# Two extra 512-column products per group of sixteen narrow sums: the edge layer's last sums and the sums behind the message loop

## The chip, the cores and the metric

The kernel runs on one core of one Trainium2 chip. The metric is the device time of one execution in microseconds (us); the time before is the median of three runs, 36760.22 us (36759.47 to 36788.16).

## The reference, cut to what matters

Four graph layers with residuals and layer norms over 12500 nodes with 32 features, 212500 edges. The change touches the end of the second and a part of the fourth.

```python
# second layer (edge layer)
ef = jnp.concatenate([x[row], x[col]], axis=-1)
h = jax.nn.relu(batch_norm(ef @ W1 + b1, gamma1, beta1))
h = jax.nn.relu(batch_norm(h @ W2 + b2, gamma2, beta2))
out = jax.ops.segment_sum(h, row, num_segments=x.shape[0])
...
# fourth layer, six steps
for _ in range(STEPS):
    msg = jnp.einsum('ei,eio->eo', out[src], w_e)
    agg = jax.ops.segment_sum(msg, dst, num_segments=n_nodes) + conv_bias
    m = jax.nn.relu(agg)
    h = _gru_cell(m, h, gru_wih, gru_whh, gru_bih, gru_bhh)
    out = h
```

## The kernel before, in words

All segment sums are matrix products. The edges are sorted by bucket (100 buckets of 125 nodes) and cut into tiles of 128 edges; sixteen tiles are a group (`G = 16`), and 1760 tiles in 110 groups hold all edges (`NG = PG = 110`). For a tile, a 0/1 matrix `hit` (or `apart`) of 128 edges by 125 nodes is the stationary operand, and the 32 features of its 128 edges are the moving one: one narrow sum. In float32 every product is two passes on TensorE, each with its own weight load, so a group of narrow sums is 32 passes of 32 columns.

**The edge layer's last sums** are the phase `l1c` (lines 1579 to 1638). Five sets of buffers go round in a hardware loop. SyncE fetches `h` and `mt` (lines 1596, 1597) once TensorE has finished the sums that used the set. VectorE scales `h` (1614), makes the 0/1 matrices of the whole group in one comparison (`hit`, 1615) and adds the shift (1618); ScalarE applies relu (1604). TensorE waits for `hits` and `relued`, then makes sixteen narrow sums (line 1634) into `p_acc`, 7 banks of PSUM, at a column read from a register. After the loop VectorE copies `p_acc` to `ACC` (line 1620).

**The message phase** `l3m` (lines 1876 to 2176) runs six times, in a loop over `STEPS`. Its main loop takes 104 groups of edges (`TG`): per tile two 512-column products (line 2066, `hid` times `en2`) give the edge's 32x32 matrix, VectorE, GpSimd and ScalarE multiply and reduce it, and TensorE makes the narrow sums of an older tile (`sum_up`, line 2082) into `p_sum`. The sums go by destination, in 110 groups (`PG`), so the last six groups are left when the messages are all there. TensorE's part of that tail is the loop `pe.Fori(TG // 2, PG // 2)`, at line 2106: three turns of two groups, each group sixteen calls of `sum_up(..., tail=True)`. Beside it VectorE builds the 0/1 matrices (`find`, line 2126), four for each sem `found`, waiting until the sums that used them are made, and adds `p_sum` to the node sums (`add`, line 2118) once a group's sixteen sums are made; ScalarE clears `p_sum` (line 2014). The end of the phase is a barrier of all engines, and then phase `l3g`, the gated update, begins with a transpose (line 2205).

Three other phases are spoken of in the prediction. `order_src` and `order_dst` (lines 395 on) run 512-column products with 101 rows (line 506). `l0` (line 941 on) has per group sixteen narrow sums (line 1069), then four products of 512 columns with 128 rows (line 807), so eight passes in a row, then four transposes (line 798). `l1u` (line 1551 on), just ahead of `l1c`, makes two products with `ones` as the stationary operand and 512 moving columns (line 1560).

Of the kernel before, what the change touches and what calls it, by code (L numbers as in the profile page):

```python
# [22 lines left out]
P = 128  # L23
# [10 lines left out]
G = 16  # L34
# [23 lines left out]
def build(nc, a, out):  # L58
# [6 lines left out]
    class Phase(ExitStack):  # L65
# [6 lines left out]
        def sb(self, name, shape, dt=F32):  # L72
            return self.enter_context(nc.sbuf_tensor(f"{self.tag}_{name}", shape, dt))
# [37 lines left out]
    with top:  # L111
# [4 lines left out]
        ones = sb("ones", [P, P])  # L116
# [481 lines left out]
        en2 = sb("en2", [EH, D * D])  # L598
# [980 lines left out]
        with Phase("l1c") as ph:  # L1579
            SETS = NBUF  # L1580
            mt = [ph.sb(f"mt{r}", [P, G, SR]) for r in range(SETS)]
            h = [ph.sb(f"h{r}", [P, GD]) for r in range(SETS)]
            hit = [ph.sb(f"hit{r}", [P, G, LO]) for r in range(SETS)]
            p_acc = ph.ps("p_acc", [P, -(-W // 512) * 512])
            in_ = [ph.sem(f"in_{r}") for r in range(SETS)]
            hits, moved, relued, summed, cleared, begun = (ph.sem(n) for n in ("hits", "moved", "relued", "summed", "cleared", "begun"))
            with nc.Block() as block:
                @block.sync
                def _(sp):
                    with sp.Fori(0, NG // SETS) as i:  # L1590
                        for r in range(SETS):
                            g = i * SETS + r

                            sp.wait_ge(summed, g + 1)
                            sp.sem_inc(begun, 1)
                            sp.dma_start(h[r][:, :], edge_h2[:, bass.ds(g * GD, GD)]).then_inc(in_[r], 16)
                            sp.dma_start(mt[r][:, :, :], by_src[:, bass.ds(g * G, G), :]).then_inc(in_[r], 16)

                @block.scalar
                def _(act):  # L1600
                    with act.Fori(0, NG // SETS) as i:
                        for r in range(SETS):
                            act.wait_ge(moved, i * SETS + (r + 1))
                            act.activation(h[r][:, :], h[r][:, :], ACT.Relu).then_inc(relued, 1)

                @block.vector
                def _(dve):
                    wide, spread = [P, G, D], [P, G, LO]
                    dve.memset(p_acc[:, :], 0.0).then_inc(cleared, 1)
                    with dve.Fori(0, NG // SETS) as i:  # L1610
                        for r in range(SETS):
                            dve.wait_ge(in_[r], i * 32 + 32)
                            v = h[r][:, :].rearrange("p (t f) -> p t f", f=D)
                            dve.tensor_tensor(v, v, scale2[:, None, :].broadcast_to(wide), ALU.mult)
                            dve.tensor_tensor(hit[r][:, :, :], iota_lo[:, None, :].broadcast_to(spread),
                                              mt[r][:, :, 1:2].broadcast_to(spread), ALU.is_equal).then_inc(hits, 1)
                            dve.drain()
                            dve.tensor_tensor(v, v, shift2[:, None, :].broadcast_to(wide), ALU.add).then_inc(moved, 1)
                    dve.wait_ge(summed, NG + SETS)
                    dve.tensor_copy(ACC[:, :], p_acc[0:LO, 0:W])  # L1620

                @block.tensor
                def _(pe):
                    pe.sem_inc(summed, SETS)
                    pe.wait_ge(cleared, 1)
                    with pe.Fori(0, NG // SETS) as i:
                        for r in range(SETS):
                            g = i * SETS + r
                            pe.load(row_regs, off_s[0:1, bass.ds(g * G, G)])
                            pe.wait_ge(hits, g + 1)  # L1630
                            pe.wait_ge(relued, g + 1)
                            for j in range(G):
                                at = pe.snap(row_regs[j], min_val=0, max_val=W - D)
                                ins = pe.matmul(p_acc[0:LO, bass.ds(at, D)], hit[r][:, j, :],
                                                h[r][:, j * D:(j + 1) * D], start=False, stop=True,
                                                skip_group_check=True)
                            ins.then_inc(summed, 1)
            ph.end()

        def residual(tag, y):  # L1640
# [232 lines left out]
        with nc.Fori(0, STEPS) as step:  # L1873


            with Phase("l3m") as ph:
# [11 lines left out]
                rest = [ph.sb(f"rest{r}", [P, REST]) for r in range(RING)]  # L1888
                p_w = [ph.ps(f"p_w{s}", [P, HD]) for s in range(2)]
                p_sum = [ph.ps(f"p_sum{s}", [P, G * D]) for s in range(2)]  # L1890
                meta_in = [ph.sem(f"meta_in{s}") for s in range(2)]
                lo_in = [ph.sem(f"lo_in{s}") for s in range(2)]
                hid_in = [ph.sem(f"hid_in{s}") for s in range(2)]
# [18 lines left out]
                with nc.Block() as block:  # L1912
# [146 lines left out]
                    @block.tensor  # L2059
                    def _(pe):  # L2060
                        def matrices(i, s, j):
                            t = (i * 2 + s) * G + j

                            pe.wait_ge(used, t + 1)
                            for c in range(2):
                                ins = pe.matmul(p_w[j % 2][:, c * 512:(c + 1) * 512], hid[s][:, j * P:(j + 1) * P],  # L2066
                                                en2[:, c * 512:(c + 1) * 512], start=True, stop=True)
                            ins.then_inc(mats, 1)

                        def sum_up(i, s, j, tail=False):  # L2070
                            g = i * 2 + s
                            if j == 0:
                                pe.load(slot_regs, slot_d[0:1, bass.ds(g * G, G)])
                                pe.load(row_regs, window_d[0:1, bass.ds(g * G, G)])
                                pe.wait_ge(found if tail else hits, g * 4 + 4)

                                pe.wait_ge(joined, (TG * PARTS if tail else g * PARTS + PARTS) + JOINED)

                                pe.wait_ge(cleared, g + 1)
                            at = pe.snap(row_regs[j], min_val=0, max_val=(G - 1) * D)  # L2080
                            of = pe.snap(slot_regs[j], min_val=0, max_val=(RB * G - 1) * D)
                            pe.matmul(p_sum[s][0:LO, bass.ds(at, D)], apart[s][:, j, :], slots[:, bass.ds(of, D)],  # L2082
                                      start=False, stop=True, skip_group_check=True).then_inc(summed, 1)

                        def group(i, s, older=True, newer=True):
                            pe.wait_ge(hid_in[s], i * 16 + 16)
                            for j in range(G):
                                matrices(i, s, j)
                                if j >= LATER:
                                    if newer:  # L2090
                                        sum_up(i + (s - 1), 1 - s, j - LATER)
                                elif older:
                                    sum_up(i - 1, s, G - LATER + j)

                        pe.sem_inc(summed, SUMMED)
                        pe.sem_inc(mats, MATS)
                        group(0, 0, older=False, newer=False)
                        group(0, 1, older=False)
                        with pe.Fori(1, TG // 2) as i:
                            group(i, 0)  # L2100
                            group(i, 1)
                        for j in range(G - LATER, G):
                            sum_up(TG // 2 - 1, 0, j)
                        for j in range(G):
                            sum_up(TG // 2 - 1, 1, j)
                        with pe.Fori(TG // 2, PG // 2) as i:
                            for s in range(2):
                                for j in range(G):
                                    sum_up(i, s, j, tail=True)

                    @block.vector
                    def _(dve):
# [222 lines left out]
```

## Time and profile before

| | |
|---|---|
| median of three runs | 36760.22 us |
| the profiled execution, its own time | 36759.45 us |
| its span, first to last instruction | 36757.7 us |
| mean granted TensorE clock | 0.807 of full speed |
| TensorE busy (matmul) | 27737.6 us, 75% |
| VectorE busy | 25860.5 us, 70% |
| GpSimd busy | 28300.5 us, 77% |
| ScalarE busy | 12358.7 us, 34% |

PE is a matmul and PEld a weight load on TensorE; DVE is VectorE, ACT ScalarE, POOL GpSimd, SP SyncE, and a trailing q marks the engine's sequencer. [...]

### The profile page before, as it was taken

How to read it: one execution, taken by the hardware profiler on the slowest of the kernel's cores; microseconds unless marked ns; L12 is line 12 of the kernel's file. 1: busy time of each engine (PE TensorE's matmuls, PEld its weight loads, DVE VectorE, ACT ScalarE, POOL GpSimd, SP SyncE). 2: the span in 40 equal slices, each digit the busy share in tenths (PEclk: the TensorE clock that was granted, in tenths of full speed). 3: DMA queues.
4: the chain of work that ended last, by engine and by line, in shares of the span. 5: the costliest groups of instructions: out<-in, count | busy, mean ns of one | idle time of the engine just before them, and what ended most of it. 6: DMA issues, size and time to landing. Idle time of an engine off the chain costs nothing. (4 is left out here: it accounts for less than half of the span.)

```text
span 36757.7 us, 442832 instructions
## 1 busy us (share of the span) xinstructions
PE 27737.6 (75%) x91956; PEld 15930.9 (43%) x91957; DVE 25860.5 (70%) x34107; ACT 12358.7 (34%) x38546; POOL 28300.5 (77%) x30158
## 2 busy tenths in 40 slices
PE   6333346655583333499999999999999999999999
PEld 5000014445583333344444444444444444444444
DVE  8444432222451121399999999999999999999998
ACT  0000001111200000155555555555555555555554
POOL 1776777767507767699979997999799979988997
PEclk8555556655655555599999999999999999999999
DMA  0221012221310000111111111111111111111111
GB/s 19 48 47 29 23 39 82 81 33 27 84 41 14 14 14 14 23 49 49 49 45 49 49 49 45 49 49 49 45 49 49 49 45 49 49 45 48 49 49 44
DMA packets 1452401, 1590.59 MB, mean 43 GB/s; under 512 B 953756, under 2 KB 1115535, under 8 KB 1346959
## 3 DMA queue, kind: packets, MB, share of 16 engines
q1 hardware_dynamic: 743720, 1056.16, 9.1%
q0 software_dynamic: 645120, 473.02, 7.4%
q10 hardware_dynamic: 63360, 59.50, 0.6%
q14 instruction: 169, 1.38, 0.0%
q8 instruction: 32, 0.52, 0.0%
HBM read 1342.34 MB, written 246.33 MB: 43 GB/s over the span
## 5 line engine op out<-in xcount | busy, mean ns | idle before, releaser
L2066 PE MATMUL l3m_p_w<-en,l3m_hid 128*128 128x512 f32 x39936 | 19534.1, 617 | 177.2 <-DVE l3m_prod L2147 101.1
L2136 DVE TENSOR_REDUCE l3m_xg<-l3m_prod 128x32 f32<-128x1056 f32 x9984 | 12423.2, 1244 | 0.3
L1957 POOL DMA_INDIRECT l3m_xg<-wide_table,l3m_mt x9984 | 9783.8, 980 | 2452.9 <-issue 1549.9
L2147 DVE TENSOR_TENSOR l3m_prod<-l3m_p_w,l3m_xg 128x704 f32<-128x704 f32 x9984 | 8827.0, 884 | 542.0 <-ACT l3m_rest L2010 541.9
L1966 POOL TENSOR_TENSOR l3m_prod<-l3m_rest,l3m_xg 128x320 f32<-128x320 f32 x9984 | 8741.6, 876 | 366.6 <-ACT l3m_rest L2010 192.5
L2066 PEld LDWEIGHTS l3m_p_w<-en,l3m_hid 128*128 128x128 f32 x39936 | 6785.0, 189 | 5141.0 <-issue 4795.3
L2010 ACT COPY l3m_rest<-l3m_p_w 128x320 f32<-128x320 f32 x9984 | 4254.7, 426 | 9434.1 <-PE l3m_p_w L2066 8033.8
L2082 PEld LDWEIGHTS l3m_p_sum<-room,l3m_apart 128*125 128x125 f32 x21120 | 3936.3, 197 | 5586.1 <-issue 5586.1
L1996 ACT ACTIVATE l3m_apart<-iota_lo,l3m_lo 128x125 f32<-128x125 f32 x9984 | 3998.6, 401 | 0.0
L2082 PE MATMUL l3m_p_sum<-room,l3m_apart 128*125 x21120 | 3318.9, 246 | 644.6 <-issue 619.9
L893 POOL DMA_INDIRECT l2a_rows<-table,l2a_mt x1664 | 1575.9, 947 | 1619.3 <-DMA l2a_mt<-dst_meta 1112.6
L2020 ACT COPY l3m_prod<-l3m_xg 128x32 f32<-128x32 f32 x9984 | 2510.2, 251 | 0.0
L1254 POOL DMA_INDIRECT l1a_xg<-table,l1a_mt x1760 | 1684.9, 957 | 658.8 <-issue 658.8
L1010 POOL DMA_INDIRECT l_xg<-table,l_mt x1760 | 1674.1, 951 | 594.6 <-issue 536.0
L531 POOL DMA_INDIRECT by_dst<-order_src_rec,order_src_idx x1664 | 1631.2, 980 | 594.3 <-issue 505.8
L893 POOL DMA_INDIRECT l2b_rows<-table,l2b_mt x1664 | 1575.9, 947 | 657.0 <-issue 506.7
L531 POOL DMA_INDIRECT by_src<-order_dst_rec,order_dst_idx x1664 | 1627.6, 978 | 585.2 <-issue 506.9
L506 PE MATMUL order_dst_p_pos<-order_dst_count,band 101*128 101x512 f32 x832 | 823.7, 1140 | 1385.3 <-DVE order_dst_count L479 1385.3
L927 PE MATMUL l2a_p_acc<-l2a_rows,l2a_hit 128*125 x3520 | 759.6, 396 | 1450.0 <-SPq L860 1450.0
L927 PE MATMUL l2b_p_acc<-l2b_rows,l2b_hit 128*125 x3520 | 759.6, 396 | 1420.1 <-SPq L860 1420.1
L506 PE MATMUL order_src_p_pos<-order_src_count,band 101*128 101x512 f32 x832 | 823.7, 1141 | 1322.7 <-DVE order_src_count L479 1322.7
L2001 ACT ACTIVATE l3m_apart<-l3m_apart,ones 128x500 f32<-128x500 f32 x2496 | 1777.8, 712 | 81.2
(378 smaller groups left out, 19850.9 us busy)
## 6 DMA issues: line engine op xcount, KB each, us to landing
l3m_hid<-hid_t SPq DMA_DIRECT2D x624, 1024.0 KB
l3m_xg<-wide_table,l3m_mt POOLq DMA_INDIRECT x9984
hid_t<-l_hid SPq DMA_DIRECT2D x110, 1024.0 KB, 4.0
order_src_bk<-dst_bucket SPq DMA_DIRECT2D x52, 808.0 KB
order_dst_bk<-src_bucket SPq DMA_DIRECT2D x52, 808.0 KB
l_rec<-by_dst SPq DMA_DIRECT2D x110, 272.0 KB, 2.8
l_xg<-table,l_mt POOLq DMA_INDIRECT x1760
l1a_xg<-table,l1a_mt POOLq DMA_INDIRECT x1760, 2.4
```

Of the source, the lines that this page charges most:

```text
L531: pool.indirect_dma_start(rows, bass.IndirectOffsetOnAxis(ap=idx[s][:, t:t + 1], axis=0), rec[s][:, t, :], None).then_inc(sent[s], 16)
L893: pool.indirect_dma_start(rows[:, s * G + j, :], None, tab[:, :], bass.IndirectOffsetOnAxis(ap=mt[s][:, j, 0:1].bitcast(I32), axis=0)).the ...
L1957: pool.indirect_dma_start(xg[s][:, j, 0:2 * D], None, wide_table[:, :], bass.IndirectOffsetOnAxis(ap=mt[s][:, j, 0:1].bitcast(I32), axis=0 ...
L1966: pool.tensor_tensor(prod[j % RING][:, OWN:D, 0:D], o_i(rest[j % RING][:, :]), state_of(s, j, D - OWN), ALU.mult).then_inc(pooled, 1)
L1996: act.activation(apart[s][:, j, :], iota_lo[:, :], ACT.Abs, scale=-1.0, bias=lo[s][:, j:j + 1]).then_inc(distances, 1)
L2001: act.activation(quarter, quarter, ACT.Relu, scale=-1.0, bias=ones[:, 0:1]).then_inc(hits, 1)
L2010: act.copy(rest[j % RING][:, :], p_w[j % 2][:, OWN * D:HD]).then_inc(copied, 1)
L2020: act.copy(prod[j % RING][:, :, D:D + 1], xg[s][:, j, D:2 * D, None]).then_inc(biased, 1)
L2066: ins = pe.matmul(p_w[j % 2][:, c * 512:(c + 1) * 512], hid[s][:, j * P:(j + 1) * P], en2[:, c * 512:(c + 1) * 512], start=True, stop=True)
L2082: pe.matmul(p_sum[s][0:LO, bass.ds(at, D)], apart[s][:, j, :], slots[:, bass.ds(of, D)], start=False, stop=True, skip_group_check=True).th ...
L2136: dve.tensor_reduce(xg[s][:, j, 2 * D:3 * D], prod[j % RING][:, :, :], AX, ALU.add).then_inc(msgs, 1)
L2147: dve.tensor_tensor(prod[j % RING][:, 0:OWN, 0:D], o_i(p_w[j % 2][:, 0:OWN * D]), state_of(s, j, OWN), ALU.mult).then_inc(used, 1)
```

## The change

`l1c` and `l3m` get a PSUM bank `p_warm` that nobody reads. In `l1c` TensorE makes a product of `ones` (128x128) with the first 512 columns of `en2` (128 rows) after the ninth and after the sixteenth narrow sum of each of the 110 groups, the second of them behind the sum that signals `summed`. In the loop behind the message loop it makes the same product after the eighth and the sixteenth narrow sum of each of the six groups, in each of the six steps. Neither product waits for a semaphore or signals one.

```diff
@@ l1c @@
             p_acc = ph.ps("p_acc", [P, -(-W // 512) * 512])
+            p_warm = ph.ps("p_warm", [P, 512])
...
                                 ins = pe.matmul(p_acc[0:LO, bass.ds(at, D)], hit[r][:, j, :],
                                                 h[r][:, j * D:(j + 1) * D], start=False, stop=True,
                                                 skip_group_check=True)
+                                if j == G // 2:
+                                    pe.matmul(p_warm[:, :], ones[:, :], en2[:, 0:512], start=True, stop=True)
                             ins.then_inc(summed, 1)
+                            pe.matmul(p_warm[:, :], ones[:, :], en2[:, 0:512], start=True, stop=True)
@@ l3m @@
                 p_sum = [ph.ps(f"p_sum{s}", [P, G * D]) for s in range(2)]
+                p_warm = ph.ps("p_warm", [P, 512])
...
                             for s in range(2):
                                 for j in range(G):
                                     sum_up(i, s, j, tail=True)
+                                    if j % 8 == 7:
+                                        pe.matmul(p_warm[:, :], ones[:, :], en2[:, 0:512], start=True, stop=True)
```

## Rows read from the trace of the kernel before

**Rows 1.** The page: busy time of the engines, and the clock in 40 slices.

```profile
PE 27737.6 (75%) x91956; PEld 15930.9 (43%) x91957; DVE 25860.5 (70%) x34107; ACT 12358.7 (34%) x38546; POOL 28300.5 (77%) x30158
...
PEclk8555556655655555599999999999999999999999
```

**Rows 2.** Busy by stretch: start:end, length, busy (instructions) by engine, PEclk, DMA share, GB/s.

```profile
10140.00:10880.00 740.00, 738.81 (x3519) 738.68 (x3518) 384.55 (x327) 68.62 (x109) 0.00 (x0) 0.50 0.16 42
...
740.00:5200.00 4460.00, 1647.44 (x1664) 415.76 (x1664) 1989.58 (x2531) 76.55 (x285) 3258.74 (x3328) 0.50 0.15 35
...
5250.00:7250.00 2000.00, 1289.88 (x4394) 945.09 (x4394) 534.13 (x1898) 372.63 (x596) 1514.82 (x1593) 0.66 0.28 82
```

**Rows 3.** Groups of instructions by shape, in 10120 to 10900 us (phase l1c).

```profile
L1634 PE MATMUL l1c_p_acc<-l1c_h,l1c_hit 128*125 128x32 f32 x3520 | 739.4, 396 | 13.4 <-ACT l1c_h L1604 13.4
...
L1615 DVE TENSOR_TENSOR l1c_hit<-iota_lo,l1c_mt 128x2000 f32<-128x2000 f32 x110 | 245.8, 2235 | 0.0
L1618 DVE TENSOR_TENSOR l1c_h<-l1c_h,shift 128x512 f32<-128x512 f32 x110 | 76.1, 692 | 12.5 <-issue 4.4
...
L1620 DVE COPY acc_room<-l1c_p_acc 125x3200 f32<-125x3200 f32 x1 | 3.5, 3492 | 26.8 <-PE l1c_p_acc L1634 26.8
```

**Rows 4.** Waits in the same stretch: total us, times, longest.

```profile
DVE l1c_h L1614 <- DMA l1c_mt<-by_src: 316.2, 103, 4.4
```

**Rows 5.** Timeline around the first step's tail: start us, length us, engine, instructions.

```profile
18861.38 1.93 PEld L2082 LDWEIGHTS l3m_p_sum<-room,l3m_apart 128*125 128x125 f32 x17 [0.24 <-issue]
...
18867.55 47.24 PE L2082 MATMUL l3m_p_sum<-room,l3m_apart 128*125 x224 [4.12 <-ACT room L2026]
...
18894.67 0.87 DVE L2126 TENSOR_SCALAR l3m_apart<-iota_lo,l3m_lo 128x125 f32<-128x125 f32 x4 [0.81 <-PE l3m_p_sum L2082]
...
18914.93 0.69 DVE L2118 TENSOR_TENSOR acc_room<-acc_room,l3m_p_sum 125x512 f32 x1 [6.02 <-PE l3m_p_sum L2082]
...
18920.44 0.65 PE L2205 MATMUL l3g_p_t<-ident,acc_room 125*128 125x125 f32 x2 [5.64 <-PEq L85]
```

**Rows 6.** Busy by stretch: the tail of the first and of the sixth step.

```profile
18867.50:18914.50 47.00, 46.95 (x224) 46.95 (x224) 23.95 (x100) 3.54 (x6) 0.00 (x0) 0.50 0.01 1
...
36600.00:36647.00 47.00, 46.68 (x223) 46.55 (x222) 23.50 (x98) 3.54 (x6) 0.00 (x0) 0.50 0.01 1
```

**Rows 7.** Timeline of phase l0: two blocks of wide passes, and weight loads in a third.

```profile
5577.90 4.94 PE L807 MATMUL l_p_e<-l_attr_t,en 128*128 128x512 f32 x8
...
5618.95 0.34 PEld L807 LDWEIGHTS l_p_e<-l_attr_t,en 128*128 128x128 f32 x1 [0.52 <-issue]
5619.80 0.34 PEld L807 LDWEIGHTS l_p_e<-l_attr_t,en 128*128 128x128 f32 x1 [0.52 <-issue]
...
5621.89 0.19 PEld L807 LDWEIGHTS l_p_e<-l_attr_t,en 128*128 128x128 f32 x1 [0.24 <-issue]
5622.32 0.19 PEld L807 LDWEIGHTS l_p_e<-l_attr_t,en 128*128 128x128 f32 x1 [0.24 <-issue]
...
6683.87 6.61 PE L807 MATMUL l_p_e<-l_attr_t,en 128*128 128x512 f32 x8
```

**Rows 8.** Busy by stretch and granted clock inside two of those blocks.

```profile
5580.20:5580.40 0.20, 0.20 (x1) 0.00 (x0) 0.20 (x2) 0.20 (x1) 0.20 (x1) 0.50 0.59 82
5580.40:5580.60 0.20, 0.20 (x2) 0.08 (x1) 0.20 (x2) 0.20 (x1) 0.20 (x1) 0.91 0.02 0
...
6688.60:6689.80 1.20, 1.20 (x2) 0.36 (x2) 0.35 (x2) 0.42 (x1) 0.94 (x1) 0.51 0.12 16
```

**Rows 9.** Timeline of phase order_src: the pairs of passes with 101 rows.

```profile
1213.24 0.50 PEld L506 LDWEIGHTS order_src_p_pos<-order_src_count,band 101*128 101x128 f32 x2 [1.47 <-DVE order_src_count L479]
1215.21 0.50 PEld L506 LDWEIGHTS order_src_p_pos<-order_src_count,band 101*128 101x128 f32 x2 [1.47 <-DVE order_src_count L479]
```

**Rows 10.** Timeline of phase l1u: the two products with ones as weights.

```profile
10122.27 2.04 PE L1560 MATMUL l1u_p_a<-sums,ones 128*128 128x512 f32 x2 [5.65 <-PEq L85]
10124.10 1.91 PE L1560 MATMUL l1u_p_a<-squares,ones 128*128 128x512 f32 x2
```

## The prediction

> **What bounds the kernel now.** I read the page first. TensorE is busy 75% of the span, VectorE 70%, GpSimd 77% [rows 1]: no engine bounds the whole, so what matters is who sets the pace in the two places that the change touches. The same rows have the clock: in the first 17 of the 40 slices it is between 0.5 and 0.8 most of the time, from there on near full speed. The slices are 919 us wide, too coarse for the two places, so I asked for busy time by stretch.
>
> [...] VectorE's comparison takes 2.235 us and its two 512-column operations 0.692 us each, 3.62 us per group [rows 3]; it stands 316.2 us waiting for fetches, which SyncE only issues when TensorE has freed a set [rows 4]. TensorE is the bound, and behind its last sum only the copy of 3.492 us depends on it.
>
> The loop behind the message loop looks the same. Sixteen narrow sums that still belong to the code before it and the 96 of the loop, 224 passes, run from 18867.55 without a gap, 47.24 us [rows 5], 0.210 us per pass, at clock 0.50. TensorE is busy in 46.95 of 47 us in the first step and 46.68 of 47 in the sixth [rows 6]; I read the four between, and they are alike. VectorE waits there for TensorE (0.81 us before a quarter of the 0/1 matrices, 6.02 us before the last `add`) [rows 5].
>
> **The price of an added pass.** A 512-column float32 product is two passes. In `l0` the weight loads of such passes come 0.85 us apart while the clock is low (5618.95, 5619.80) and 0.43 us apart once it is high (5621.89, 5622.32) [rows 7], and each next load lies beside the running pass. [...] So a product costs 2 x 0.853 = 1.707 us slow and 0.853 us fast, in a stream where TensorE has no gap. The same product with `ones` as weights, in `l1u`, has starts 10124.10 - 10122.27 = 1.83 us apart, its first load standing alone [rows 10]. The upper bound for a product is 1.707 plus one more load that stands alone, 0.21 us: 1.92 us. The lower bound is that the pass also hides a load that now stands alone, 1.707 - 0.21 = 1.50 us. I take 1.707, since the block in `l0` follows narrow sums just as here.
>
> **Does the clock rise?** Everything hangs on this. What the rows show TensorE doing before a rise, at the same kinds of pass:
> - Narrow sums alone keep it busy all the time and the clock stays low for 740 us [rows 2].
> - In `l0`, eight wide passes in a row follow narrow ones. I read these blocks over the whole phase. The quickest rise is of this kind: block from 5577.90, clock 0.50 up to 5580.40 and up within the next 0.2 us [rows 7, 8], so after some 2.5 us of nothing but wide passes. Another block began at 6683.87 and the clock was still low until almost 6689.8, nearly 6 us [rows 7, 8]. None rose earlier than 2.5 us. The mean clock of the phase is 0.66 [rows 2].
> - In `order_src` and `order_dst` a pair of 512-column passes comes every 1.97 us (1213.24, 1215.21) [rows 9], wide passes for 1.707 / 1.97 = 87% of the time in blocks of eight such pairs, and the clock is 0.50 for all 4460 us [rows 2]. These have 101 rows instead of 128, so they are weaker evidence, but they are far denser than what is added here.
>
> The new stream has blocks of two wide passes, 1.707 us, between 14 to 18 narrow ones (2.94 to 3.78 us): wide passes for 34% of the time. It never has 2.5 us of them in a row. It is denser than narrow sums alone, but it lies well on the low side of every rise that I could read. I take it that the clock stays at 0.50 in both places.
>
> [...]
>
> **The sum.**
> - `l1c`: 110 groups x 2 products. Nothing covers them: TensorE is the bound, and each product holds up the narrow sums behind it. The very last follows the signal of the last sum and lies beside VectorE's copy of 3.492 us [rows 3]. So 219 x 1.707 = +373.8 us. VectorE, ScalarE and the fetches need 3.62 us or less of a group that becomes 10.13 us; they wait longer, all for TensorE.
> - Tail: six groups x 2 = 12 products a step. The last one starts beside the last `add`, 0.69 us from 18914.93 [rows 5], and would end near 18914.6 + 1.9 = 18916.5, 0.9 us after the `add`. The barrier takes the later of the two, so it costs about 1.0 us. 11 x 1.707 + 1.0 = 19.8 us a step, x 6 = +118.7 us. `find`, `add` and ScalarE's clearing keep their work and get more slack; nothing waits for the added product but TensorE's own next instruction, and at the end the barrier.
> - The extra bank costs nothing that a row shows: no engine reads it, and consecutive products into it follow one another on TensorE in order. The message loop itself and `l3g` are not changed. A rise or fall elsewhere may fall a little earlier or later against the work, which I bound by 15 us in all, either way.
>
> Sum +492.5 us. Against the profiled execution's own 36759.45 us that is 37252 us; the median of the runs is 0.8 us above it, so 37253 us, 1.34% slower. At the bounds of the product (1.50 and 1.92 us, 291 of them or so on the path) the sum moves by -60 and +62 us.
>
> **The rivals.**
> 1. *The clock rises in both places, faster than before.* The decisive point is one: whether pairs of wide passes every eight narrow sums are enough from the low level. [...] Against it: the three readings above. Price: at the high clock, narrow passes take (1.93 - 0.19) / 16 = 0.109 us each, from the 17 loads just ahead of the first tail [rows 5]; a group is 32 x 0.109 + 4 x 0.427 = 5.20 us, still above VectorE's 3.62. `l1c`: 110 x 5.20 = 572, against 739.4: -167. Tail: 6 x 5.20 = 31.2, against 192 x 0.210 = 40.3: -9.1 a step, -55. In sum -222: 36538 us. Chance 0.05.
> 2. *It rises in one place alone.* In `l1c` only (there is more time for it, one rise would do if it then held): -167 + 119 = -48, 36712 us, within the bound of no change. In the tail only: +374 - 55, 37079 us. Chances 0.02 and 0.01.
> 3. *The change does not cost what it says*, the products being hidden or dropped: 36760 us. For it: nothing reads the bank. Against it: no gap of TensorE in either place could hold them [rows 2, 6]. Chance 0.02.
>
> **How the numbers follow.** The forecast has 0.90. About 0.2%, some 73 us, is what a measurement of this kernel can tell from no change. Faster: rival 1, 0.05. Same: rival 2 in `l1c` and rival 3, 0.04. Slower: forecast and the tail-only case, 0.91. The predicted time is the forecast's. The range takes the bounds of a product's cost on both sides, 37192 to 37315; the other cases hold less than 2 in 10 and stay outside.
>
> **What the changed kernel's profile would show.** In `l1c`: the stretch is some 1113 us long instead of 739, TensorE busy all of it, PEclk 0.50, a new group of 440 passes of 128x512 with weight loads 0.85 us apart in pairs, the narrow passes unchanged at 0.210. VectorE's wait for the fetches grows by about 3.4 us a group. In the tail: PEclk 0.50 until `l3g`, `add` every 10.1 us instead of 6.7, 72 products over the six steps, `l3g` beginning 19.8 us later in its step. I am wrong if PEclk in either stretch reads 1.00: then the narrow loads come 0.11 us apart and the time is below that of before. I am wrong in a size, not the mechanism, if the clock is 0.50 and a group in `l1c` takes other than 10.13 us.

## The result, and the profile after

The changed kernel takes 37270.07 us (median of four runs, 37267.67 to 37272.03) against 36759.85 us: a ratio of 1.0137, 95% interval 1.0121 to 1.0153. It is slower, inside the predicted range, 17 us above the predicted 37253. Its profiled execution has a span of 37270.2 us, 512.5 us more than before.

From the page of the changed kernel, the lines that answer to [rows 1], and one of the DMA queues:

```profile
PE 28241.2 (76%) x92540; PEld 16129.4 (43%) x92541; DVE 25855.0 (69%) x34107; ACT 12351.1 (33%) x38546; POOL 28285.4 (76%) x30158
...
PEclk8555556655655555599999999999999999999999
...
q8 instruction: 78, 1.28, 0.0%
```

TensorE is busy 504 us more, and the line of the granted clock (PEclk, in tenths of full speed) is the same digit by digit, though its slices are 932 us long now. Nothing in it rose. Keep the last line in mind (packets, then MB): in the kernel before it reads 32 and 0.52.

Busy time by stretch of the changed kernel, to be read beside [rows 2] and [rows 6]: `l1c`, the tail of the first step, the tail of the sixth. Columns as there, PEclk third from the end.

```profile
10140.00:11250.00 1110.00, 1110.00 (x3941) 884.03 (x3942) 383.17 (x326) 68.61 (x109) 0.00 (x0) 0.50 0.11 28
...
19243.00:19309.00 66.00, 65.70 (x246) 54.33 (x246) 24.19 (x102) 3.62 (x7) 0.00 (x0) 0.50 0.01 1
...
37092.00:37158.00 66.00, 65.65 (x245) 54.28 (x246) 24.23 (x102) 3.67 (x7) 0.00 (x0) 0.50 0.01 1
```

TensorE has no gap in `l1c` (1110.00 of 1110 us busy) and next to none in the tails (65.70 and 65.65 of 66 us), and the granted clock is 0.50 of full speed in all three. The 110 pairs of products in `l1c` are there, and nobody's work shrank or grew but TensorE's. The groups by shape of the same stretch, against [rows 3]:

```profile
L1635 PE MATMUL l1c_p_acc<-l1c_h,l1c_hit 128*125 128x32 f32 x3520 | 750.2, 388 | 13.4 <-ACT l1c_h L1605 13.4
L1641 PE MATMUL l1c_p_warm<-en,ones 128*128 128x512 f32 x220 | 226.2, 1132 | 0.0
L1639 PE MATMUL l1c_p_warm<-en,ones 128*128 128x512 f32 x220 | 226.2, 1131 | 0.0
```

440 passes of 128x512, none of them after an idle moment (0.0). The busy times of these groups are not their cost: the three add up to 1202.6 us in a stretch of 1110, and in the timeline below the record of the first pair ends at 10159.76, 0.21 us after the start of the narrow sum behind it. The cost is read from starts, in TensorE's timeline of one group:

```profile
10157.70 2.06 PE L1641 MATMUL l1c_p_warm<-en,ones 128*128 128x512 f32 x2
10159.55 3.83 PE L1635 MATMUL l1c_p_acc<-l1c_h,l1c_hit 128*125 128x32 f32 x18
10163.19 2.06 PE L1639 MATMUL l1c_p_warm<-en,ones 128*128 128x512 f32 x2
10165.04 2.99 PE L1635 MATMUL l1c_p_acc<-l1c_h,l1c_hit 128*125 128x32 f32 x14
10167.85 2.06 PE L1641 MATMUL l1c_p_warm<-en,ones 128*128 128x512 f32 x2
```

From one L1641 to the next is 10167.85 - 10157.70 = 10.15 us, a group. From the first to the last narrow sum, `l1c` was 739.0 us (10139.4 to 10878.4) and is now 1114.2 (10139.1 to 11253.3): +375.2 us, over 219 products 1.713 us each. What VectorE has left over goes where the prediction said, into the wait for a fetch, which was 316.2 us in [rows 4]:

```profile
DVE l1c_h L1615 <- DMA l1c_mt<-by_src: 674.1, 104, 6.7
```

The end of the first step's tail in the changed kernel, against [rows 5]:

```profile
19305.98 3.41 PE L2087 MATMUL l3m_p_sum<-room,l3m_apart 128*125 x16
19309.21 2.06 PE L2116 MATMUL l3m_p_warm<-en,ones 128*128 128x512 f32 x2
19309.52 0.69 DVE L2125 TENSOR_TENSOR acc_room<-acc_room,l3m_p_sum 125x512 f32 x1 [9.45 <-PE l3m_p_sum L2087]
...
19316.05 0.65 PE L2212 MATMUL l3g_p_t<-ident,acc_room 125*128 125x125 f32 x2 [4.79 <-PEq L85]
```

The last product starts just ahead of the last `add` and outlasts it. The tail's narrow sums take 65.69 us instead of 46.85, and from the last of them to `l3g`'s first product it is 6.76 us instead of 5.74 (7.06 instead of 6.04 in the first step): 19.9 us a step, +119.2 us over six.

Together 375.2 + 119.2 = 494.4 us, where the prediction has 492.5. That leaves 512.5 - 494.4 = 18 us that no predicted term holds. The boundaries of the phases in the two traces show where they are: between the steps. From `l3g`'s last product to the next step's first message product it was 13.2, 13.0, 13.0, 13.1 and 13.2 us, and is 16.7, 15.9, 17.9, 18.7 and 16.1: some 20 us more in the five gaps. The message loops themselves are 3413.5 to 3413.9 us in both kernels. Such a gap in the kernel before:

```profile
18980.42 0.45 PE L1830 MATMUL l3g_sp_b<-en2b,state_t 128*125 128x128 f32 x2 [0.47 <-DVE room L1835]
...
18988.42 0.36 SPq L1919 DMA_DIRECT2D l3m_mt<-dst_meta  x1
18988.92 0.35 SPq L1929 DMA_DIRECT2D l3m_hid<-hid_t  x1
...
18993.80 2.93 PE L2066 MATMUL l3m_p_w<-en,l3m_hid 128*128 128x512 f32 x3 [12.93 <-DMA l3m_hid<-hid_t]
```

and the same gap in the changed kernel:

```profile
19376.34 0.45 PE L1834 MATMUL l3g_sp_b<-en2b,state_t 128*125 128x128 f32 x2 [0.48 <-DVE room L1839]
...
19384.11 0.36 SPq L1924 DMA_DIRECT2D l3m_mt<-dst_meta  x1
19388.03 0.35 SPq L1934 DMA_DIRECT2D l3m_hid<-hid_t  x1
...
19393.21 3.78 PE L2071 MATMUL l3m_p_w<-en,l3m_hid 128*128 128x512 f32 x4 [16.41 <-DMA l3m_hid<-hid_t]
```

TensorE waits for `hid` in both, but SyncE issues that fetch 3.92 us behind the first one here, and 0.50 us before. In the code SyncE issues it once `mats` has been raised, which is among the first things TensorE does in the phase: so it is TensorE that comes late, with nothing to wait for. The `q8 instruction` queue says what it may be late for. In the kernel before it moves nothing after 18958 us, the end of the first step; in the changed one it moves nine packets in every turn of the step loop from there on. A packet is 1.28 MB / 78 = 16 KB. The view of DMA queues in this gap, of the changed kernel:

```profile
q8 instruction: 2, 0.03, 0.9%
```

The same view of the kernel before has no such line. Is it the longer tail of the phase itself that brings this about, or the 40 instructions more in `l1c`, a phase that had ended thousands of us before? That became the second question of the experiments.

### The profile page after: what moved, and what is told of

It is laid out like the page before. It is cut to its first block and busy times, and to the rows that moved or that the text cites. A ratio compares the mean times of both kernels' runs of the same rounds, so it can differ in the third digit from the quotient of the medians.

```text
span 37270.2 us, 444000 instructions
## 1 busy us (share of the span) xinstructions
PE 28241.2 (76%) x92540; PEld 16129.4 (43%) x92541; DVE 25855.0 (69%) x34107; ACT 12351.1 (33%) x38546; POOL 28285.4 (76%) x30158
## 3 DMA queue, kind: packets, MB, share of 16 engines
q8 instruction: 78, 1.28, 0.0%
```

## The experiments

**On the clock**, the theory: from 0.50 a pair of wide passes cannot lift it and costs 1.71 us. The rival: the order of the filler is of no account, and only its amount counts. **On the 18 us**, the theory at first: TensorE's instructions are fetched anew in each step because the tail's own code grew. The rival: the added code of `l1c` does it, by moving the step loop to another place in TensorE's program. Most kernels here ran once, beside one run of the kernel before, and differences are against that run: 36758.31 us for the two halves of the change, the four in a row and the start in `l1c`; 36756.12 for the longer program, the start for the tail, both starts and 384 columns; 36754.49 for 256 columns and the first kernel with drains. The last two kernels ran five times each. Runs of the kernel before lie between 36750 and 36768 us, one at 36788, so a difference of some 20 us counts only with the trace beside it.

**The change in `l1c` alone.** The diff of the change without its `l3m` part.

> The change in l1c alone; the loop behind the message loop is as before. Theory (clock stays low, every product costs two passes of 0.853 us with nothing to hide them): l1c longer by 219 x 1.71 = 375 us, PEclk 0.50 in it, execution near 37135 us. Second theory, for the 20 us that the changed kernel has beyond the sum (its gaps from the end of l3g to the next message loop are 15.9 to 18.7 us, before 13.0 to 13.2): that comes of TensorE's longer program in the step loop, which is fetched anew in each step. Then here the gaps are 13.1 us and the instruction queue q8 has 32 packets as before. Rival: the 20 us come of l1c or of where the clock's changes fall; then the gaps are longer here too and the time is near 37155 us.

37152.54 us, +394.2. `l1c` takes the same 1114.2 us, and the gaps between steps are 17.0, 19.0, 16.9, 18.1 and 16.2 us though no line of the step is changed (87.2 us in sum instead of 65.5). The stretch of `l1c`, and the queue's line of the page:

```profile
10137.00:11251.00 1114.00, 1114.00 (x3957) 887.51 (x3958) 383.90 (x326) 68.60 (x109) 0.00 (x0) 0.50 0.10 28
```

```profile
q8 instruction: 78, 1.28, 0.0%
```

So the theory on the 18 us falls, and its rival holds: the longer gap comes with `l1c`'s part of the change.

**The change in the tail alone.** The diff of the change without its `l1c` part.

> The change in the loop behind the message loop alone. Theory: 65.7 us instead of 46.85 us for the tail of each step, 1.0 us at its end, so 6 x 19.9 = +119 us, PEclk 0.50; and with the second theory (TensorE's step loop no longer stays in its instruction store) gaps of 16 to 18 us between steps and some 78 packets on q8 instead of 32, +20 us more: execution near 36898 us. Rival to the second: gaps of 13.1 us, 36878 us.

36878.64 us, +120.3, which is the tail's 119.2 and nothing else. Tails are 65.69 us, the gaps 12.3 to 13.1, and the queue is back at its old count:

```profile
q8 instruction: 32, 0.52, 0.0%
```

The two halves add up: 394.2 + 120.3 = 514.5 us, against 512.5 for both. They do not interact.

**Longer program, no work.** Ten products of two columns ahead of `l1c`'s loop, in the kernel before: as many instructions more as the change puts into `l1c`, and next to no time.

```diff
                     pe.sem_inc(summed, SETS)
+                    for _ in range(10):
+                        pe.matmul(p_warm[:, 0:2], ones[:, :], ones[:, 0:2], start=True, stop=True)
                     pe.wait_ge(cleared, 1)
```

> Before, with ten narrow products (2 columns) at the start of l1c, in the 7 us in which TensorE waits for the first group: 40 more instructions of TensorE ahead of the step loop, as many as e1 has, and nothing that costs time where it stands. Theory (e1's extra 18 us are instruction fetches of TensorE, because the step loop lies 40 instructions later in its program): gaps of 16 to 19 us between steps, q8 with about 78 packets instead of 32, execution 36774 to 36780 us. Rival (the fetches come of the wide products or of the later start of the loop): gaps of 13.1 us, 32 packets, 36759 us.

36774.99 us, +18.9. `l1c` keeps its 739.0 us, the gaps are 17.0, 16.6, 16.4, 19.1 and 16.4 (20 us more in sum), and the queue's line is that of the change:

```profile
q8 instruction: 78, 1.28, 0.0%
```

That is the missing term by itself. It needs no wide product and no later start of the step loop, only instructions added to TensorE's program.

**Both products in a row.** The same two products of a group, but together behind the sixteenth sum, in `l1c` alone: four wide passes in a row instead of two.

```diff
-                                if j == G // 2:
-                                    pe.matmul(p_warm[:, :], ones[:, :], en2[:, 0:512], start=True, stop=True)
                             ins.then_inc(summed, 1)
-                            pe.matmul(p_warm[:, :], ones[:, :], en2[:, 0:512], start=True, stop=True)
+                            for _ in range(2):
+                                pe.matmul(p_warm[:, :], ones[:, :], en2[:, 0:512], start=True, stop=True)
```

> As e1, but both products of a group stand together behind the sixteenth narrow sum: the same passes, four wide ones in a row (3.41 us) between 32 narrow ones, instead of two and two. Theory (a rise needs over 2.5 us of nothing but wide passes ahead of it, as in every rise read in l0): now the clock rises in some of the groups, and falls again in the narrow stretch, so PEclk in l1c lies between 0.55 and 0.8 and the stage is shorter than in e1, 900 to 1080 us instead of 1115. Rival (what matters is the share of wide passes, 34% in both, or narrow sums keep the clock low whatever stands between): PEclk 0.50 and 1115 us, execution 37135 us.

36985.11 us; `l1c` takes 946.2 us for the same passes, inside the forecast. Stretches of `l1c`: the whole, then a narrow block, a wide one, a narrow one, and 20 us a little later.

```profile
10141.00:11087.00 946.00, 946.00 (x3955) 737.15 (x3955) 384.02 (x326) 68.61 (x109) 0.00 (x0) 0.59 0.12 33
...
10151.00:10154.40 3.40, 3.40 (x32) 3.22 (x30) 3.31 (x4) 0.63 (x1) 0.00 (x0) 0.99 0.02 5
10154.60:10157.80 3.20, 3.20 (x6) 1.57 (x6) 3.10 (x3) 0.63 (x1) 0.00 (x0) 0.50 0.35 92
10158.00:10161.20 3.20, 3.20 (x31) 3.12 (x29) 3.00 (x4) 0.63 (x1) 0.00 (x0) 1.00 0.00 0
...
10196.00:10216.00 20.00, 20.00 (x73) 15.86 (x72) 7.68 (x7) 1.89 (x3) 0.00 (x0) 0.50 0.11 30
```

Where the clock goes up, it does so at the end of four wide passes, and it goes down at the end of the narrow ones: there the narrow passes run fast, and the wide ones, which are only filler, run slow. This happens in 52 of the 110 groups, which then take 6.96 us. The others stay at 0.50 throughout and take 10.14 us, as in the change, so the mean is 0.59. Four in a row sometimes raise what two and two never did here, and in no group did the high clock outlast the 32 narrow passes.

**A start, then the change's own products.** The change in `l1c` alone, and seven more products in a row ahead of the loop.

```diff
                     pe.sem_inc(summed, SETS)
+                    for _ in range(7):
+                        pe.matmul(p_warm[:, :], ones[:, :], en2[:, 0:512], start=True, stop=True)
                     pe.wait_ge(cleared, 1)
```

> As e1, with seven products (14 wide passes) in a row ahead of l1c's loop, in the 7 us in which TensorE waits for the first group. Theory: the clock is up when the sums begin. What is open is whether pairs of products in each group then hold it. If they hold it: 5.2 us a group, l1c 572 us instead of 739, PEclk 1.00, execution near 36593 us, faster than both kernels. If they do not: the clock falls within the first groups and the stage is as in e1, execution 37130 to 37140 us. I hold the first for the likelier (0.6): l1b stays at 1.00 with TensorE busy some 70% of the time with passes of 128 columns.

36611.17 us: 147 us faster than before, 541 faster than the same kernel without the seven. `l1c` takes 572.7 us, as far from 739.0 as the first rival's price says (110 x 5.20 = 572). The stretch of `l1c` in this kernel:

```profile
10146.00:10718.00 572.00, 572.00 (x3953) 466.82 (x3953) 383.34 (x326) 68.64 (x109) 0.00 (x0) 1.00 0.20 54
```

and TensorE's timeline at its start:

```profile
10137.42 8.15 PE L1627 MATMUL l1c_p_warm<-en,ones 128*128 128x512 f32 x14 [5.28 <-PEq L85]
10145.53 2.15 PE L1637 MATMUL l1c_p_acc<-l1c_h,l1c_hit 128*125 128x32 f32 x18
10147.51 1.10 PE L1641 MATMUL l1c_p_warm<-en,ones 128*128 128x512 f32 x2
10148.46 1.61 PE L1637 MATMUL l1c_p_acc<-l1c_h,l1c_hit 128*125 128x32 f32 x14
```

14 passes in a row bring the clock up, and the pairs that could not raise it in 1110 us keep it at 1.00 for 572 us. What was missing in the change was a beginning. The forecast's 36593 lacks the 18 us of the fetches: the gaps are 16.4 to 16.9 us here, and `q8` has 78 packets.

**How little holds it.** The same kernel with the groups' products cut to 384 and to 256 columns; the seven at the start stay whole.

```diff
-                                    pe.matmul(p_warm[:, :], ones[:, :], en2[:, 0:512], start=True, stop=True)
+                                    pe.matmul(p_warm[:, 0:384], ones[:, :], en2[:, 0:384], start=True, stop=True)
...
-                            pe.matmul(p_warm[:, :], ones[:, :], en2[:, 0:512], start=True, stop=True)
+                            pe.matmul(p_warm[:, 0:384], ones[:, :], en2[:, 0:384], start=True, stop=True)
```

> As e4, the products of the groups with 384 columns instead of 512 (the start's with 512). Theory open: if the narrower products still hold the clock, a group takes 32 x 0.109 + 4 x 0.320 = 4.8 us, l1c 525 us, execution 36563 us. If they do not, the clock falls early in the stage and stays low: 32 x 0.210 + 4 x 0.64 = 9.3 us a group, l1c 1021 us, near 37060 us. Between the two, if it falls late or only in some runs. I hold both for alike.

> As e9, with 256 columns in the products of the groups. Theory (there is a width below which the products no longer hold the clock; e4 and e9 lie above it, narrow sums alone below): if 256 still holds it, a group takes 32 x 0.109 + 4 x 0.213 = 4.35 us, l1c 478 us, execution near 36503 us. If not, the clock falls in the first groups and a group takes 32 x 0.210 + 4 x 0.427 = 8.4 us: l1c 927 us, execution near 36950 us. I hold the fall for likelier (0.6), since the wide passes are then only a fifth of the time.

With 384 columns 36551.70 us, `l1c` 526.0 us at 1.00. With 256 columns 36955.08 us in its one run, `l1c` 923.6 us: the price of a clock that holds and the price of one that falls, each as worked out. Stretches of the latter:

```profile
10136.00:10142.00 6.00, 6.00 (x40) 4.63 (x38) 5.53 (x6) 1.26 (x2) 0.00 (x0) 1.00 0.11 39
...
10142.00:11061.00 919.00, 919.00 (x3922) 879.58 (x3922) 379.72 (x323) 67.97 (x108) 0.00 (x0) 0.50 0.12 34
```

After the seven products the clock is up, and in the first group it falls and never comes back. One size smaller, and the same device costs 201 us instead of saving 204. Widths between 256 and 384 were not tried, nor the start without any products in the groups.

**A start for the tail.** The change in the tail alone, four products in the wait of 4.12 us ahead of the tail [rows 5], and pairs in the group between them too.

```diff
+                        for _ in range(4):
+                            pe.matmul(p_warm[:, :], ones[:, :], en2[:, 0:512], start=True, stop=True)
                         for j in range(G):
                             sum_up(TG // 2 - 1, 1, j)
+                            if j % 8 == 7:
+                                pe.matmul(p_warm[:, :], ones[:, :], en2[:, 0:512], start=True, stop=True)
```

> As e2, with four products in TensorE's 4.1 us wait ahead of the tail, and the pair of products also in the last group before the loop. Theory (the added pairs hold the high clock but cannot raise it, as e1 and e4 show for l1c): PEclk 1.00 through the tail, 224 narrow passes at 0.109 us and 13 products at 0.853 us, 35.5 us instead of 46.85 from the first sum of the tail to the last, 0.2 us at its end: 6 x -11.2 = -67 us, execution near 36691 us. Rival (the 0.7 us left of the wait lets the clock fall): as e2 plus 6 x 3.4 us, near 36900 us. The gaps between steps stay at 13 us if the 24 instructions added in the loop do not carry it over the same edge as in e1; if they do, +18 us in either case.

36837.96 us: some 40 us better than the tail alone, and still 82 slower than before. Neither number was hit. The first step's tail by stretch, its start and its rest:

```profile
18869.20:18887.00 17.80, 16.43 (x108) 12.52 (x108) 14.29 (x65) 1.77 (x3) 0.00 (x0) 1.00 0.02 2
18888.00:18925.00 37.00, 37.00 (x135) 29.76 (x135) 8.73 (x35) 1.18 (x2) 0.00 (x0) 0.50 0.00 0
```

and the timeline where it turned:

```profile
18880.90 1.93 PE L2083 MATMUL l3m_p_sum<-room,l3m_apart 128*125 x16 [0.21 <-DVE l3m_apart L2133]
...
18883.28 3.20 DVE L2133 TENSOR_SCALAR l3m_apart<-iota_lo,l3m_lo 128x125 f32<-128x125 f32 x16 [1.78 <-DMA l3m_lo<-pair_lo]
...
18887.02 2.82 PE L2083 MATMUL l3m_p_sum<-room,l3m_apart 128*125 x16 [0.65 <-DVE l3m_apart L2133]
```

High at first, but now TensorE is the faster one. The groups at the high clock take 5.7 to 6.1 us instead of 5.20, because VectorE makes the 0/1 matrices in 3.20 us after a wait of 1.78 us for `lo`, and adds `p_sum` in 0.69 us. TensorE is idle for 1.4 of the 17.8 us, its longest wait, 0.65 us, stands at the end of them, and 0.8 us behind it the clock falls. Five tails took 55.3 to 56.1 us and fell 18 to 19 us after their first sum. The second step's took 67.3: there the clock fell after 2.0 us, and ahead of it stood only the wait of 0.61 us that every tail has in this kernel. So that the wait of 0.65 us made it fall is not shown; what decides, is open.

The run also bears on the second question. Its 40 added instructions all lie inside the step loop and none ahead of it, and the gaps are 12.2, 16.6, 16.2, 13.0 and 16.6 us: three of the five turns fetched the loop's instructions anew, about 10 of the 82 us.

```profile
q8 instruction: 60, 0.98, 0.0%
```

**Both starts together.** The last two edits in one kernel.

> The change in both places, each with the clock brought up first: e4 and e6 together. Theory: the two parts add up, e4's -147 us and -67 us, the gaps of 16 to 17 us already in e4's: execution near 36544 us. Rival: if the bridge fails in the tail, 36611 + 140 = 36750 us.

36693.02 us: `l1c` 572.6 us at 1.00, tails 56.2, 55.4, 56.1, 66.9, 54.1 and 66.9 us (in the two long ones the clock fell after 2.4 us), `q8` 78. The tail's part costs more than it gives even so: against the kernel with the start in `l1c` alone it is 82 us slower. So the kernels below leave the tail alone.

**Putting the fetches back.** The 384-column kernel, and 196 `drain` instructions for TensorE in the phase `l2f`, where it has nothing else to do, so that the step loop moves on through the program.

```diff
+                    if tag == "l2f":
+                        @block.tensor
+                        def _(pe):
+                            for _ in range(196):
+                                pe.drain()
```

> [...] Theory (what decides is where the step loop lies against the pieces of 16 KB, not how long the program is): gaps between steps back to 13.1 us, q8 near 33 packets, execution 18 us below e9, 36534 us, plus at most 5 us where the drains outlast VectorE's work. Rival (a longer program ahead of the loop is always fetched anew): gaps of 16 to 18 us, 36552 us or more.

The gaps are 13.0 to 13.2 us again, and the queue's line:

```profile
q8 instruction: 33, 0.54, 0.0%
```

Still more instructions ahead of the loop, and the fetches are gone: so a longer program ahead of it is not the cause as such. The packets are 78 with 40 and with 68 instructions more ahead of the loop and 33 with 264 more, so what counts is where the loop lies; its own length counts too, as the 60 packets with 40 more inside it show. The time is 36568.86 us, though, no lower than without the drains. They outlast VectorE's work in `l2f` by 3.6 us, and stages that the edit does not touch took longer in this execution: TensorE reached `l1u` 16.9 us later than in the 384-column run, and `l2a` and `l2b` took 4.3 and 4.5 us more. One execution cannot say more, so the last two kernels ran in five rounds beside each other: the 384-column kernel again, and one with the drains split over two such phases, 98 each, where they fit beside VectorE.

```diff
+                    @block.tensor
+                    def _(pe):
+                        for _ in range(98):
+                            pe.drain()
```

> The same as e9, timed. Theory: 36552 us, 0.55% faster than before; e12 is 18 us below it, the price of the fetches.

> As e11, the 196 drains split over the two phases l2e and l2f, 98 each, so that they should lie wholly beside VectorE's 10 us there. Theory: l1c 526 us instead of 739 (the start of seven products, then pairs of 384 columns that hold the high clock), 6 us of the start beyond TensorE's wait at most, and no fetches in the steps: 36534 us, 0.6% faster than before, in every run. Rival (the high clock is held in some runs only, as in e6's tail): single runs near 36740 or 37000 us.

The 384-column kernel: median 36558.19 us (36547.55 to 36567.54), 0.9947 of the kernel before, interval 0.9933 to 0.9961. With the drains: 36540.86 us (36536.38 to 36554.21), 0.9941, interval 0.9927 to 0.9954, beside 36756.97 us of the kernel before. The second is 17 us below the first, near the 18.9 us that the ten small products cost, though the two intervals overlap; the gaps of its trace are 12.0 to 13.2 us, against 15.9 to 16.5. Its `l1c`, and its queue:

```profile
10150.00:10665.00 515.00, 514.58 (x3871) 457.02 (x3869) 384.35 (x327) 69.24 (x110) 0.00 (x0) 1.00 0.22 60
```

```profile
q8 instruction: 33, 0.54, 0.0%
```

It beats both kernels: 216 us below the one before, and 729 below the changed one, which was timed at another time.

## Why the prediction was right, point by point

- **What bounds the two places.** TensorE without a gap in both: right. In `l1c` it is 1110.00 of 1110 us busy where it was 738.81 of 740 [rows 2], and VectorE's wait for fetches grew from 316.2 to 674.1 us at no cost.
- **The clock stays at 0.50.** Right, in `l1c` and in all six tails. The argument was read from rows, by how many wide passes come in a row before a rise. The run with four in a row shows that this order matters: the same passes, otherwise ordered, took 946.2 instead of 1114.2 us. It rose in only 52 of 110 groups, though. TensorE was busy for 1110.00 of 1110 us at 0.50 without a rise, and 14 wide passes in a row ahead of the same loop brought the clock to 1.00.
- **The price of a product.** 1.707 us was taken, 1.713 measured. The 0.853 and 0.427 us of a pass are finer than the prediction's rows, which tell 0.85 and 0.43; the run with a start in `l1c` shows 0.853 at the low clock (weight loads at 10138.41 and, three passes on, at 10140.97) and 0.428 at the high one (10141.98 and, six on, 10144.55). The 0.21 us for a load that stands alone was the author's estimate, and no run shows it as such; in its place the product of `l1u` behind an idle TensorE took 1.83 us, 0.12 more than one in a stream. `l1c` +373.8 predicted, +375.2 measured; the tail with its overhang +118.7 predicted, +119.2 measured. The bounds of 1.50 and 1.92 us were far wider than this term needed.
- **"A rise or fall elsewhere ... which I bound by 15 us in all".** This is the step that was off. The clock line of the page is as before digit by digit, but a term of 18 to 20 us was missing: TensorE's instructions, fetched anew in each turn of the step loop. It was priced at nothing, since nothing in the message phase was thought to be changed but the tail. The profile of before could not have shown it, but the page had the counter in which it would appear, `q8 instruction: 32` (78 in the changed kernel).
- **Rival 1.** Its condition was not met; it had been given a chance of 0.05. Its price for `l1c`, 572 us, was met by the 572.7 us of the run with a start. Its price for the tail, 5.20 us a group, was wrong: the bound of VectorE's 3.62 us per group in `l1c` was carried over to a place where VectorE also waits for `lo`, and the groups at the high clock came to 5.7 to 6.1 us. That is still below the 6.72 us of a group without filler at the low clock (32 passes of 0.210), so by these two numbers filler in the tail would gain at most some 1 us a group, and only if the clock stayed up to the end, which it did in no tail of either run.
- **Rivals 2 and 3.** Neither was met: both places stayed at 0.50, and the products were neither hidden nor dropped, as all 440 passes of `l1c` and 144 of the tails are in the trace and cost 1.713 us a pair.
- **What was not thought of.** The prediction asked if the pairs would raise the clock, and touched on keeping it up only in an aside of rival 2 ("one rise would do if it then held"). They are two questions, and the answers differ.

## What to carry to other kernels

In this kernel filler for TensorE's clock was two devices: a run of wide passes in a row that brought it up (14 of them, to 1.00), and sparser ones that kept it up (a product of 512 or of 384 columns about every eight narrow sums). With only the second it was paid for at the slow rate, 1.713 us a product at 0.50, and gave nothing; with both, but pairs of 256 columns, the kernel was 201 us slower than with neither (one run). So read the granted clock at the beginning of the loop, not the mean. Look first whether TensorE would still be the bound at the high clock; in the tail it was not (5.7 to 6.1 us a group instead of 5.20), the start gained some 40 us of the 120 that the filler cost, and the clock did not stay up. And after any edit compare the packets of the instruction queues: here they grew from 32 to 78, and a loop thousands of us behind the edit took 18 to 20 us more for its place in the program.

## What the runs showed of the hardware that was not expected

- The clock's rise and its hold differ: 512-column pairs every eight narrow sums leave it at 0.50 for 1110 us from below, and at 1.00 for 572 us from above. With 384 columns `l1c` still took 526 us at 1.00; with 256 (one run) the clock fell in the first group.
- Four wide passes in a row in each group made it swing within the group, up for the narrow passes (0.99 to 1.00) and down for the wide (0.50), but in 52 of 110 groups only.
- The step loop had its instructions fetched anew in each turn, in pieces of 16 KB, or not, depending on where it lay and how long it was: 32 packets before, 78 with 40 small instructions more ahead of it, 33 with 264 more ahead of it, and 60 (three turns of five) with 40 more inside it. It cost 3 to 6 us in each turn that fetched, 18 to 20 us in all. Why turns of one program differ, is open. That SyncE's first `hid` fetch carries the delay is read from the two traces and from the code; which instructions are fetched at that moment, the trace does not say.
